# An eight-core adapter, recurrence and mixture kernel: products into an unused bank in the last block, and a third spare place for half a weight set

## The chip, the cores and the metric

The kernel runs as one program on the 8 cores of one Trainium2 chip, four cores on each of two dies. Each core has its own TensorE (PE), VectorE (DVE), ScalarE (ACT), GpSimd (POOL), a SyncE queue (SP) that issues DMAs, and 16 DMA engines. The metric is the device time of one execution in microseconds, that of the slowest core. Three runs of the kernel before gave 1168.38, 1169.54 and 1170.57 us; the median is 1169.54.

## What is computed

`x` is 4 sequences of 512 tokens of 256 numbers. Four residual layers follow one another:

```python
x = x + L0_ffn(L0_cond(x, cond))   # low-rank conditioned projection, then a top-2 mixture of 8 small experts
x = x + L1_ffn(L1_cond(x, cond))   # an LSTM over the 512 tokens, then 2 shared + 8 routed experts, 256 -> 1024 -> 256
x = x + L2_ffn(L2_cond(x, cond))   # tanh(x W_ih + h W_hh), then a top-2 mixture of 8 experts, 256 -> 256
x = x + L3_ffn(L3_cond(x, cond))   # conditioned adapter, then a shared and 8 gated experts, the best one for chosen tokens
```

The part that can't be spread over tokens is the recurrence of layer 1:

```python
h_bar = xp_t + prev_h @ Wh
i, f, o = (sigmoid(h_bar[:, k*H:(k+1)*H]) for k in range(3)); g = tanh(h_bar[:, 3*H:4*H])
next_c = f * prev_c + i * g
next_h = o * tanh(next_c)
```

## The kernel before

Two cores share a sequence. Both run the whole recurrence of 512 steps for it; everything behind the recurrence is done for one's own half of the tokens. Each float32 operand of a product is kept as a sum of two float16 tiles, high and low, so that a product is three matmuls.

**Three stretches of time.** In the opening a core computes layer 0 and the inputs of the recurrence (`first`, parts `("tile", i)`), and splits the large weights: 12 sets (10 experts of layer 1, the experts of layer 2, the experts of layer 3), each in two halves of 1 MB, are written in float16 to `split_weights` in HBM. Then the recurrence runs. The tokens are cut into three windows, (0, 230), (230, 386) and (386, 512); as soon as one is through the recurrence, its block (`chunk(q)`) is worked through. Blocks 0 and 1 are cut into slots (`chunk_plan`), and one slot's work is put between two steps (`slot()` calls `step(t)`), on each engine in the same order. The third block, q = 2, has 63 tokens of one's own, and no step is left to put it between: it runs alone after the recurrence.

**The stages of a block.** `uT` (transpose the states), `log1` (gate logits), `xnT` (transpose the normalised rows), `up` and `down` for the experts 0 to 9 with the gates (`g1T`, `gate1`, `bias1`, `rT`) between expert 0 and its `down`; then `z2`, `sum1T`, `log2` and `exp2` for 8 experts; `x3T`, `mid`, `y3T`, `log3`, `shared` and `hid3` for 8 experts; `nT`, `outs` and `out3` for 8 experts. The order is that of the plan, on every engine. Products go to the PSUM banks `DP` (three, in turn) and `AP` (two, in turn); `d_wait` and `a_wait` wait until the bank is free. The three banks `LGA`, `LGB` and `LGO` hold the gates of the recurrence and are not used after it.

**The weight sets.** A set e has place(q, e): six places `EW[half][0..5]`, and in the third block two more: `RESIDENT_PLACE`, over resident weights that are not needed after the last tile of the opening, and `INPUTS_PLACE`, over the recurrence's inputs `XP`, free after its last step. In the third block the sets 0 to 7 have the places 0 to 7 and the sets 8 to 11 the places 0 to 3 again. `USES` counts how often a place was filled, and `before(q, e)` names the set that was in it. SP issues the loads set by set, the half for `up` first, and waits ahead of each until the place is free: half 0 after the last `up` of the set that was there, half 1 after its `down`. SP's queue is in order, so a load whose place is free can stand behind one that is not. The output rows of block q-1 are issued behind the loads of block q (`rows_out`).

**How TensorE waits for a set.** `loaded(half, e)` waits on the semaphore of the place and the half for 16 increments for each load, 32 in the resident place, which takes two DMAs.

Of the kernel before, what the change touches and what calls it, by code (L numbers as in the profile page):

```python
# [18 lines left out]
T = 512  # L19
# [6 lines left out]
NQ = len(WINDOWS)  # L26
NOWN = sum(OWN)
TILES = T // P
E = 8
# [10 lines left out]

NB, SPLIT_NB = 6, 3

RESIDENT_PLACE, INPUTS_PLACE = NB, NB + 1
# [250 lines left out]
def before(q, e):  # L294

    at, k = USES[q, e]
    return next((x for x in USES if USES[x] == (at, k - 1)), (-1, 0))
# [18 lines left out]
def adaln_lstm_moe(nc, a, out, split):  # L316
    with ExitStack() as ctx:
# [86 lines left out]
        w_in = [[sem(f"w_in{h}{i}") for i in range(NB + 2)] for h in range(2)]  # L404
# [37 lines left out]
        def place(q, e):  # L442
            return USES[q, e][0]

        def loads(q, e):
            return USES[q, e][1] + (place(q, e) >= SPLIT_NB)

        def load_count(q, e):
            return 16 * loads(q, e) * (2 if place(q, e) == RESIDENT_PLACE else 1)
# [9 lines left out]
        def ew(half, q, e, at, n):  # L459
            hi, lo = set_half(half, place(q, e))  # L460
# [57 lines left out]
        def _(sp):  # L518
# [68 lines left out]
            def half_set(q, e, half):  # L587
                at = place(q, e)
                if at == RESIDENT_PLACE:
                    for dst, part in zip(set_half(half, at), range(2)):  # L590
                        sp.dma_start(dst, split[e, half, :, part * HW:(part + 1) * HW]).then_inc(w_in[half][at], 8 * 2)
# [7 lines left out]

            for q in range(NQ):  # L600
                for e in range(SPLIT_NB if q == 0 else 0, NEW):

                    if place(q, e) == RESIDENT_PLACE:
                        sp.wait_ge(d_fill, d_at(("tile", TILES - 1), "xp", GC - 1) + 1)
                    if place(q, e) == INPUTS_PLACE:
                        sp.wait_ge(l_pre[2], T)
                    q0, e0 = before(q, e)
                    part = ("chunk", q0)
                    if q0 >= 0 and e0 >= NE1:
                        sp.wait_ge(d_fill, d_at(part, "exp2" if e0 == NE1 else "hid3", E - 1) + 1)  # L610
                    elif q0 >= 0:
# [1424 lines left out]
```

## Time and profile before

| | us |
|---|---|
| median of three runs | 1169.54 |
| the profiled execution | 1168.25 |
| its slowest core (6), from the first to the last instruction | 1166.2 |
| its fastest core (1) | 1154.1 |
| TensorE matmuls busy, core 6 | 1047.8 |
| VectorE busy, core 6 | 876.6 |
| ScalarE busy, core 6 | 578.9 |

On core 6 the last step of the recurrence ends at about 1071 us; the third block takes the rest. The profile is a recording of one execution, with the core that took longest on the page. "PEclk" is the TensorE clock that was granted, as a share of full speed: 0.50 is 1.2 GHz, 1.00 is 2.4 GHz. "DMA share" is the busy share of the core's 16 DMA engines. The idle time of an engine is put down to what ended it; "issue" means that the profile shows nothing it waited for. Matmul durations are modelled; the time from start to start says more of a stream of them.

### The profile page before, as it was taken

What the parts mean: (1) busy time and instruction counts of PE and PEld (TensorE: products, weight loads), DVE (VectorE), ACT (ScalarE), POOL (GpSimd) and SP (SyncE); (2) the same over time, 40 slices, a digit from 0 to 9 for tenths busy, and PEclk for the clock granted to TensorE, in tenths of its full rate; (3) what the DMA queues carried; (4) which work ended last, traced back from release to release, by engine and by line L of the source; (5) the groups of instructions that cost most, each with busy time, mean ns of one, the idle gap of its engine ahead of it and who ended that gap; (6) DMA issues with size and microseconds to landing.
All of it is one profiled execution on the core that took longest, in us unless ns stands there. A gap on an engine that the chain in (4) does not pass through costs nothing.

```text
span 1166.2 us, 56225 instructions; the slowest of 8 cores (1154.1 to 1166.2 us)
## 1 busy us (share of the span) xinstructions
PE 1047.8 (90%) x22273; PEld 947.8 (81%) x22273; DVE 876.6 (75%) x6977; ACT 578.9 (50%) x3226; POOL 22.6 (2%) x41
## 2 busy tenths in 40 slices
PE   7599999999989998889999999998999989998685
PEld 2378888888878887789999998987999988877674
DVE  1688888888888888877777777788777767787355
ACT  1354655565555565545555554434555544334541
POOL 1001000000000200000000000000000000000000
PEclk9655555555555555555555555555555555555987
DMA  9402345455355553372232331110144540133700
GB/s 272 147 4 70 122 149 170 140 165 173 116 185 176 183 175 110 112 273 75 76 148 100 123 147 40 75 67 12 39 152 175 187 161 30 75 105 117 262 34 3
DMA packets 40372, 144.12 MB, mean 124 GB/s; under 512 B 4610, under 2 KB 5282, under 8 KB 31917
## 3 DMA queue, kind: packets, MB, share of 16 engines
q1 hardware_dynamic: 39629, 139.63, 35.2%
q8 instruction: 174, 2.85, 1.0%
q0 software_dynamic: 480, 0.92, 0.3%
q14 instruction: 89, 0.73, 0.2%
HBM read 114.58 MB, written 25.43 MB: 120 GB/s over the span
## 4 chain that ended last, share of the span: by engine, by line
PE 66%; DVE 13%; issue 11%; ACT 7%; DMA 2%; SPq 1%; DVEq 1%; POOL 0%; POOLq 0%
PE DP L1573 12%; PE LGA L1502 9%; PE LGA L1507 8%; PE AP L1573 6%; PE LGB L1507 6%; PE LGB L1502 6%; PE AP L1471 5%; PE LGO L1507 4%; PE LGO L1502 4%; DVE H L983 4%; ACT TC L728 3%; DVE LGO L970 3%; ACT TOG L725 2%; DMA EW<-in_resident 2%; ACT TG L723 1%
## 5 line engine op out<-in xcount | busy, mean ns | idle before, releaser
L723 ACT ACTIVATE TG<-LGA 128x3 f32<-128x3 f32 x512 | 88.5, 173 | 445.7 <-DVE LGA L970 445.4
L1502 PE MATMUL LGA<-H,WL 128*128 128x1 f16 x3072 | 199.9, 167 | 29.7 <-DVE H L983 11.3
L983 DVE SCALAR_TENSOR_TENSOR H<-TOG,TC 128x1 f16<-128x1 f32 x1024 | 144.1, 163 | 80.3 <-ACT TC L728 35.8
L1502 PEld LDWEIGHTS LGA<-H,WL 128*128 128x128 f16 x3072 | 161.2, 105 | 49.3 <-DVE H L983 40.8
L1502 PE MATMUL LGB<-H,WL 128*128 128x1 f16 x3072 | 194.3, 165 | 2.7 <-issue 2.7
L728 ACT ACTIVATE TC<-DC 128x1 f32<-128x1 f32 x1024 | 164.0, 201 | 6.5 <-DVE WORK L975 0.2
L1507 PE MATMUL LGA<-H,WH 128*128 128x2 f16 x3072 | 160.3, 167 | 2.5 <-issue 1.9
L1502 PEld LDWEIGHTS LGB<-H,WL 128*128 128x128 f16 x3072 | 161.3, 104 | 1.0 <-issue 1.0
L1507 PE MATMUL LGB<-H,WH 128*128 128x2 f16 x3072 | 153.0, 165 | 2.2 <-issue 2.2
L975 DVE SCALAR_TENSOR_TENSOR WORK<-TG 128x2 f32<-128x2 f32 x1024 | 139.0, 158 | 6.5
L970 DVE TENSOR_REDUCE LGA<-LGA 128x3 f32<-128x6 f32 x512 | 86.5, 169 | 65.6 <-PE LGA L1507 56.3
L1507 PE MATMUL LGO<-H,WH 128*128 128x2 f16 x2048 | 125.6, 165 | 1.7 <-issue 1.7
L1502 PE MATMUL LGO<-H,WL 128*128 128x1 f16 x2048 | 125.7, 165 | 0.9 <-issue 0.9
L1507 PEld LDWEIGHTS LGA<-H,WH 128*128 128x128 f16 x3072 | 122.0, 105 | 4.7 <-issue 3.8
L1507 PEld LDWEIGHTS LGB<-H,WH 128*128 128x128 f16 x3072 | 121.7, 104 | 2.4 <-issue 2.4
L1515 PE MATMUL LGA<-XP,IDH 128*128 128x6 f16 x512 | 103.0, 201 | 20.7 <-ACT TG L723 11.1
L1573 PE MATMUL AP<-QH,EW 128*128 128x115 f16 (+2 forms) x896 | 119.2, 259 | 2.1 <-issue 2.1
L1573 PE MATMUL DP<-GH,EW 128*128 128x115 f16 (+2 forms) x896 | 118.9, 258 | 0.8 <-DVE GL L1193 0.6
L1515 PEld LDWEIGHTS LGA<-XP,IDH 128*128 128x128 f16 x512 | 79.1, 154 | 44.0 <-ACT TG L723 33.6
L970 DVE TENSOR_REDUCE LGO<-LGO 128x2 f32<-128x4 f32 x512 | 86.7, 169 | 20.4 <-PE LGO L1507 3.1
L1573 PE MATMUL AP<-QL,EW 128*128 128x115 f16 (+2 forms) x448 | 97.9, 257 | 4.1 <-issue 4.1
L1573 PE MATMUL DP<-GL,EW 128*128 128x115 f16 (+2 forms) x448 | 98.2, 258 | 0.2 <-issue 0.2
(307 smaller groups left out, 2641.5 us busy)
## 6 DMA issues: line engine op xcount, KB each, us to landing
EW<-split_weights SPq DMA_DIRECT2D x62, 1024.0 KB, 7.6
EW<-in_stream SPq DMA_DIRECT2D x48, 512.0 KB, 4.2
split_weights<-EW SPq DMA_DIRECT2D x48, 512.0 KB, 5.6
EW<-in_factors SPq DMA_DIRECT2D x32, 256.0 KB, 4.8
EW<-in_factors SPq DMA_DIRECT2D x8, 512.0 KB, 13.0
EW<-in_resident SPq DMA_DIRECT2D x7, 512.0 KB, 14.1
XP<-split_weights SPq DMA_DIRECT2D x2, 1024.0 KB, 6.3
EW<-in_tmpw SPq DMA_DIRECT2D x6, 256.0 KB, 7.7
```

The lines of the kernel that those rows point to most:

```text
L723: A_.activation(TG[:, 4 * c:4 * c + 3], (LGA, LGB)[c][:, 8:11], ACT.Tanh, scale=1.0 / 128).then_inc(l_gate[c], 1)
L725: A_.activation(TOG[:, :], LGO[:, 8:10], ACT.Tanh, scale=1.0 / 128).then_inc(l_gate[2], 1)
L728: A_.activation(TC[:, c:c + 1], DC[:, c:c + 1], ACT.Tanh, scale=0.5).then_inc(l_tanh[c], 1)
L970: V.tensor_reduce(bank[:, 8:8 + m], bank[:, 0:2 * m].rearrange("p (m v) -> p m v", v=2), AX.X, ALU.add).then_inc(summed, 1)
L975: V.scalar_tensor_tensor(WORK[:, 2 * c:2 * c + 2], TG[:, 4 * c:4 * c + 2], 1.0, TG[:, 4 * c + 2:4 * c + 4], ALU.add, ALU.mult, accum_out=D ...
L983: V.scalar_tensor_tensor(h16[:, c, 0:1], TOG[:, c:c + 1], 1.0, TC[:, c:c + 1], ALU.add, ALU.mult).then_inc(l_hi[c], 1)
L1471: ins = PE.matmul(AP_[1][:, b * R + rr:b * R + rr + 1], src[:, b * P:(b + 1) * P], HID[:, C + c:C + c + 1], start=row_ == 0 and b == 0, st ...
L1502: ins = PE.matmul(bank[:, 2 * k:2 * k + 1], wh(WL, c, at + k), h[:, 2 * c:2 * c + 1], start=False, stop=False)
L1507: ins = PE.matmul(bank[:, 2 * k:2 * k + 2], wh(WH, c, at + k), h[:, 2 * c:2 * c + 2], start=False, stop=c == C - 1 and k == m - 1)
L1515: PE.matmul(bank[:, 0:2 * m], IDH[:, :], inputs, start=True, stop=False)
L1573: return PE.matmul(dst, l_, r_, start=start and j == 0, stop=stop and j == 3 * len(terms) - 1)
```

## The change

1. `KEEP_BUSY` names eleven stages of a block and a number for each, 40 in sum. In the third block alone, `keep_busy(stage)` issues so many matmuls of the identity with 512 columns of `DWH` into `LGA`, ahead of the wait of that stage (in `up`, `z2` and `mid` once, at the first product). The results are read by nobody. `uT` first waits until ScalarE has read the last gates from `LGA`.
2. `RECURRENT_PLACE` is a ninth place, for half 0 alone, over the 2048 columns of the recurrent weights. So `place`, `loads`, `load_count` and `before` get the half as an argument. In the third block half 0 of the sets 0 to 8 has the places 0 to 8, and 9 to 11 have 0 to 2; half 1 stays as it was. Half 0 of set 8 waits for the end of the recurrence instead of the `up` of set 0.
3. `LOAD_ORDER` is written out for the third block: set 6 (the resident place) is loaded ahead of the sets 4 and 5, and at the end the order is 8.0, 9.0, 8.1, 10.0, 9.1, 11.0, 10.1, 11.1 (set.half).

```diff
+KEEP_BUSY = {'uT': 4, 'xnT': 3, 'up': 2, 'z2': 4, 'log2': 2, 'x3T': 1, 'mid': 2, 'y3T': 4, 'log3': 2, 'nT': 10, 'outs': 4}
...
-RESIDENT_PLACE, INPUTS_PLACE = NB, NB + 1
+RESIDENT_PLACE, INPUTS_PLACE, RECURRENT_PLACE = NB, NB + 1, NB + 2
...
-            at = (q * NEW + e) % NB if q < NQ - 1 else e % (NB + 2)
-            uses[q, e] = at, held.get(at, 0)
-            held[at] = held.get(at, 0) + 1
+            for half in range(2):
+                at = (q * NEW + e) % NB
+                if q == NQ - 1:
+                    at = e if e < NB + 3 - half else e - (NB + 3 - half)
+                uses[q, e, half] = at, held.get((at, half), 0)
+                held[at, half] = held.get((at, half), 0) + 1
...
+LOAD_ORDER = [[(e, half) for e in range(SPLIT_NB if q == 0 else 0, NEW) for half in range(2)] for q in range(NQ - 1)]
+LOAD_ORDER.append([(e, half) for e in (0, 1, 2, 3, 6, 4, 5, 7) for half in range(2)] +
+                  [(8, 0), (9, 0), (8, 1), (10, 0), (9, 1), (11, 0), (10, 1), (11, 1)])
...
-            if at == RESIDENT_PLACE:
-                o = OFF["Wx_g"] + half * HW
+            if at in (RESIDENT_PLACE, RECURRENT_PLACE):
+                o = OFF["Wx_g"] + half * HW if at == RESIDENT_PLACE else 0
                 return WH[:, o:o + HW], WL[:, o:o + HW]
...
+            def free(q, e, half):
+
+                at, (q0, e0) = place(q, e, half), before(q, e, half)
+                part = ("chunk", q0)
+                if at == RESIDENT_PLACE:
+                    sp.wait_ge(d_fill, d_at(("tile", TILES - 1), "xp", GC - 1) + 1)
+                if at in (INPUTS_PLACE, RECURRENT_PLACE):
+                    sp.wait_ge(l_pre[2], T)
+                if q0 >= 0 and e0 >= NE1:
+                    sp.wait_ge(d_fill, d_at(part, "exp2" if e0 == NE1 else "hid3", E - 1) + 1)
+                elif q0 >= 0 and half == 0:
+                    sp.wait_ge(a_fill, a_at(part, "up", (e0 + 1) * UP - 1) + 1)
+                elif q0 >= 0:
+                    sp.wait_ge(d_fill, d_at(part, "down", e0) + 1)
...
+                for e, half in LOAD_ORDER[q]:
+                    free(q, e, half)
+                    half_set(q, e, half)
...
+                def keep_busy(stage):
+
+                    for _ in range(KEEP_BUSY[stage] if q == NQ - 1 else 0):
+                        PE.matmul(LGA[:, :], IDH[:, :], DWH[:, 0:512], start=True, stop=True)
...
                 def uT(i, j, last):
+                    if q == NQ - 1:
+                        pe.wait_ge(l_gate[0], T)
+                    keep_busy("uT")
                     pe.wait_ge(hs_ready, q + 1)
...
                 def y3T(i, j, last):
                     if j == 0:
                         d_wait(part, "y3T")
+                        keep_busy("y3T")
                         a_low(part, "mid", C - 1)
...
                 def nT(i, j, last):
+                    keep_busy("nT")
                     pe.wait_ge(n_row, q + 1)
```

## Rows read from the trace of the kernel before

**Rows 1.** The page's head, its part 1 (busy us, share, instructions) and part 3.

```profile
span 1166.2 us, 56225 instructions; the slowest of 8 cores (1154.1 to 1166.2 us)
...
PE 1047.8 (90%) x22273; PEld 947.8 (81%) x22273; DVE 876.6 (75%) x6977; ACT 578.9 (50%) x3226; POOL 22.6 (2%) x41
...
q8 instruction: 174, 2.85, 1.0%
```

**Rows 2.** The list of cores: span and mean granted clock.

```profile
core 0: 1165.7 us, clock 0.534
```

**Rows 3.** Stretches, core 6: length, busy us and counts, PEclk, DMA share, GB/s.

```profile
1075.90:1086.80 10.90, 9.88 (x179) 9.05 (x180) 5.43 (x27) 6.05 (x24) 0.00 (x0) 0.67 0.35 132
1086.80:1091.00 4.20, 4.08 (x137) 3.95 (x132) 2.33 (x8) 3.92 (x17) 0.00 (x0) 1.00 0.55 162
1091.00:1098.40 7.40, 3.98 (x127) 3.86 (x127) 2.91 (x10) 4.51 (x18) 0.00 (x0) 1.00 1.00 331
1098.40:1106.60 8.20, 3.98 (x126) 3.89 (x127) 2.62 (x9) 3.80 (x15) 0.00 (x0) 1.00 0.99 351
1106.60:1112.90 6.30, 5.46 (x127) 5.34 (x126) 1.79 (x7) 4.66 (x18) 0.00 (x0) 0.73 0.57 236
1112.90:1123.20 10.30, 9.68 (x298) 9.27 (x298) 5.19 (x18) 7.57 (x31) 0.00 (x0) 1.00 0.02 6
```

**Rows 4.** Timeline of SP's queue, core 6: start, length, DMA issues and their count.

```profile
1070.18 0.86 SPq L594 DMA_DIRECT2D XP<-split_weights  x2
1078.96 15.03 SPq L594 DMA_DIRECT2D EW<-split_weights  x7
...
1099.30 0.32 SPq L594 DMA_DIRECT2D EW<-split_weights  x1
```

**Rows 5.** Timeline of TensorE, core 6: first product after each of six waits.

```profile
1072.31 0.69 PE L1662 MATMUL DP<-IDF,HS 128*63 128x128 f32 x2 [2.16 <-DVE HS L1119]
...
1074.74 0.47 PE L1553 MATMUL DP<-IDF,XN 63*128 63x63 f32 x2 [1.22 <-DVE XN L1146]
...
1124.71 0.21 PE L1573 MATMUL AP<-QH,WL 128*128 128x63 f16 x1 [1.52 <-DVE QL L1202]
...
1138.71 0.21 PE L1792 MATMUL DP<-QL,IDS 128*128 128x63 f16 x1 [1.17 <-DVE ZL L1004]
...
1155.96 0.47 PE L1826 MATMUL AP<-IDF,NTM 63*128 63x63 f32 x2 [4.23 <-DVEq L876]
...
1157.89 0.42 PE L1573 MATMUL DP<-WH,ZL 128*63 128x256 f16 x1 [1.45 <-DVE ZL L1004]
```

**Rows 6.** The same view, products of 256 columns in `out3`.

```profile
1158.11 0.42 PE L1573 MATMUL DP<-WL,ZH 128*63 128x256 f16 x1
...
1161.82 0.27 PE L1573 MATMUL DP<-WL,ZH 128*63 128x256 f16 x1
1161.93 0.27 PE L1573 MATMUL DP<-WH,ZH 128*63 128x256 f16 x1
```

**Rows 7.** Stretches, second and third stage: two of core 0, two of core 2, then core 6.

```profile
1125.30:1135.40 10.10, 9.48 (x58) 7.26 (x58) 6.39 (x23) 0.20 (x1) 0.00 (x0) 0.69 0.00 0
1139.80:1151.10 11.30, 10.95 (x68) 8.27 (x68) 7.91 (x31) 0.41 (x2) 0.00 (x0) 0.76 0.01 2
...
1119.10:1128.10 9.00, 8.10 (x58) 6.37 (x58) 6.37 (x23) 0.20 (x1) 0.00 (x0) 0.84 0.00 0
1132.30:1143.50 11.20, 10.31 (x68) 7.46 (x68) 7.91 (x31) 0.41 (x2) 0.00 (x0) 0.85 0.01 2
...
1126.70:1135.90 9.20, 8.57 (x57) 6.70 (x57) 6.41 (x23) 0.20 (x1) 0.00 (x0) 0.77 0.00 0
```

**Rows 8.** Stretches inside the recurrence, core 6, columns as in rows 3.

```profile
955.40:962.40 7.00, 5.02 (x133) 4.93 (x130) 4.18 (x34) 1.79 (x13) 0.00 (x0) 0.50 0.90 344
962.40:968.20 5.80, 5.28 (x126) 4.76 (x127) 4.61 (x39) 3.23 (x19) 0.00 (x0) 0.50 0.29 119
...
1039.60:1048.30 8.70, 6.28 (x134) 4.81 (x133) 6.94 (x57) 2.86 (x21) 0.70 (x1) 0.50 0.85 289
```

More of the change, by code:

```diff
@@ L284, in uses_of_places, with before @@
         for e in range(NEW):
-            at = (q * NEW + e) % NB if q < NQ - 1 else e % (NB + 2)
-            uses[q, e] = at, held.get(at, 0)
-            held[at] = held.get(at, 0) + 1
+            for half in range(2):
[4 more added lines that the diff above has]
+                held[at, half] = held.get((at, half), 0) + 1
     return uses
 USES = uses_of_places()
-def before(q, e):
-    at, k = USES[q, e]
-    return next((x for x in USES if USES[x] == (at, k - 1)), (-1, 0))
+def before(q, e, half):
+    at, k = USES[q, e, half]
+    return next((x[0:2] for x in USES if x[2] == half and USES[x] == (at, k - 1)), (-1, 0))
+LOAD_ORDER = [[(e, half) for e in range(SPLIT_NB if q == 0 else 0, NEW) for half in range(2)] for q in range(NQ - 1)]
+LOAD_ORDER.append([(e, half) for e in (0, 1, 2, 3, 6, 4, 5, 7) for half in range(2)] +
+                  [(8, 0), (9, 0), (8, 1), (10, 0), (9, 1), (11, 0), (10, 1), (11, 1)])
 class Slots:
@@ L403, in adaln_lstm_moe @@
         split_out = [sem(f"split_out{i}") for i in range(SPLIT_NB)]
[L404 removed]
+        w_in = [[sem(f"w_in{h}{i}") for i in range(NB + 3 - h)] for h in range(2)]
         s_ln, s_lnp, s_lnT, s_ae, s_hc, s_h, s_hd = (
@@ L459, in ew @@
         def ew(half, q, e, at, n):
-            hi, lo = set_half(half, place(q, e))
+            hi, lo = set_half(half, place(q, e, half))
             return hi[:, at:at + n], lo[:, at:at + n]
@@ L587, in half_set @@
             def half_set(q, e, half):
-                at = place(q, e)
-                if at == RESIDENT_PLACE:
+                at = place(q, e, half)
+                if at in (RESIDENT_PLACE, RECURRENT_PLACE):
                     for dst, part in zip(set_half(half, at), range(2)):
-                        sp.dma_start(dst, split[e, half, :, part * HW:(part + 1) * HW]).then_inc(w_in[half][at], 8 * 2)
+                        sp.dma_start(dst, split[e, half, :, part * HW:(part + 1) * HW]).then_inc(w_in[half][at], 16)
                     return
@@ L598, in rows_out @@
                 sp.dma_start(out[OWN_AT[q]:OWN_AT[q] + OWN[q], :], RW[q][0:OWN[q], :]).then_inc(st_out, 16)
-            for q in range(NQ):
[L601 to L611, printed above, removed]
-                        sp.wait_ge(a_fill, a_at(part, "up", (e0 + 1) * UP - 1) + 1)
-                    half_set(q, e, 0)
-                    if 0 <= e0 < NE1 and q0 >= 0:
-                        sp.wait_ge(d_fill, d_at(part, "down", e0) + 1)
-                    half_set(q, e, 1)
+            def free(q, e, half):
[11 more added lines that the diff above has]
+                    sp.wait_ge(d_fill, d_at(part, "down", e0) + 1)
+            for q in range(NQ):
+                for e, half in LOAD_ORDER[q]:
+                    free(q, e, half)
+                    half_set(q, e, half)
                 if q:
@@ L622, in _ @@
             for half in range(2):
-                for i in range(NB + 2):
-                    q, e = [x for x in USES if USES[x][0] == i][-1]
-                    sp.wait_ge(w_in[half][i], load_count(q, e))
+                for i in range(NB + 3 - half):
+                    q, e, _ = [x for x in USES if USES[x][0] == i and x[2] == half][-1]
+                    sp.wait_ge(w_in[half][i], load_count(q, e, half))
         @block.gpsimd
@@ L1671, in xnT @@
                 def xnT(i, j, last):
+                    keep_busy("xnT")
                     pe.wait_ge(xn_row, q + 1)
@@ L1753, in log2 @@
                 def log2(i, j, last):
+                    keep_busy("log2")
                     bank = d_wait(part, "log2")
@@ L1799, in log3 @@
                     bank = d_wait(part, "log3")
+                    keep_busy("log3")
                     d_done(part, "y3T")
@@ L1830, in outs @@
                     if j == 0:
+                        keep_busy("outs")
                         a_low(part, "nT")
```

22 lines of the change are left out of this document (14 added, 8 removed).

## The prediction

> **What bounds the kernel now.** I read the views in the order of the rows.
>
> The spans come first. The slowest core, 6, spans 1166.2 us, the fastest 1154.1 [rows 1], core 0 1165.7 [rows 2]. The profiled execution took 1168.25 us, 2.05 us above the slowest span and 1.29 us under the median of the runs, 1169.54. I make the sum on core 6 and carry the difference over to the median.
>
> After the last step of the recurrence, at about 1070 us of core 6, nothing is left but the third block's part, and it is serial: some 95 us in which every microsecond of a stage is one of the kernel. The table by stretches says what each of its stages is limited by [rows 3]. Look at three columns: the matmul count, the granted clock and the DMA share. From 1075.9 to 1086.8 TensorE runs at a mean of 0.67, so mostly at 1.2 GHz. From 1086.8 to 1091.0 it does 137 products in 4.2 us at 2.4 GHz (clock 1.00). The next two stretches, also at 1.00, do 127 and 126 products in 7.4 and 8.2 us, with TensorE busy only 3.98 us of each and the DMA share at 1.00 and 0.99. The third does 127 in 6.3 us. Then DMA stops, and 298 products take 10.3 us, which is 4.4 us for 128.
>
> The even counts are the clue. A product is a weight load and a matmul, so 127 products are some 254 instructions. The page counts 22273 matmuls and as many weight loads, and 174 packets and 2.85 MB on the instruction queue [rows 1]: 16.4 KB a packet, and 44546 instructions over 174 are 256 a packet. So TensorE's code comes in blocks of 256 instructions by the same DMA engines that carry the weight sets, and the stretches end where a block ends. While the sets are being loaded a block takes 7.4 to 8.2 us instead of 4.2 to 4.4. The waits in the middle of the experts are waits for code, not for weights.
>
> The waits for other engines come next [rows 5]: 2.16 us before `uT`, 1.22 before `xnT`, 1.52 before `z2`, 1.17 before `y3T`, 4.23 before `nT`, 1.45 before `outs`. They are the places of the new products.
>
> **The change, part by part.**
>
> *The 40 products of 512 columns.* No row has such a product in the tail. In `out3` products of 256 columns start 0.21 us apart before the clock rises and 0.11 us apart after it [rows 6]; twice that is an estimate of 0.43 and 0.22 us for 512. Against the waits, at 1.2 GHz for the first three: `uT` 4 x 0.43 = 1.7 in 2.16; `xnT` 3 x 0.43 = 1.3 in 1.22; at 2.4 GHz `z2` 4 x 0.22 = 0.9 in 1.52, `y3T` 0.9 in 1.17, `nT` 10 x 0.22 = 2.2 in 4.23, `outs` 0.9 in 1.45. The others hold one or two. I take 0.1 us for the sum of overruns: the cover is the DVE, ACT and GpSimd work that ends each wait. If the clock is at 1.2 GHz there the cover is gone in part: `z2` 1.7 against 1.52, `y3T` 1.7 against 1.17, `nT` 4.3 against 4.23, `outs` 1.7 against 1.45, together 1.1 us. The wait of `uT` for the last gate read costs nothing: what is queued behind it on TensorE needs the sum of the halves, which comes later. The products write `LGA`, which nobody reads any more.
>
> *What the clock gives, stage by stage.* In the first microseconds little. The clock would rise some microseconds earlier, but `g1T` waits for VectorE's gates, and then short products and VectorE alternate until down 0. I take 0.3 us, between 0 and 0.8.
> In the second stage I compare cores. From `log2` to the next transposition core 0 takes 10.1 us at a mean clock of 0.69, core 2 takes 9.0 at 0.84, core 6 takes 9.2 at 0.77 [rows 7]. I take 9.0 as the floor: the first three experts fill the three banks of `DP`, and the fourth waits for VectorE's gates whatever the clock. So the stage gives 1.1 us on a core like 0 and 0.2 on core 6.
> In the third stage the same comparison gives nothing: 11.3 us at 0.76 on core 0, 11.2 us at 0.85 on core 2 [rows 7], VectorE's chain sets it. `y3T` and `log3` at 2.4 GHz: 22 products by some 0.02 us, 0.3 us after overlap. In `out3`, VectorE's additions follow right behind TensorE; I take 0.3 us, of 0 to 0.6.
> Sum of the clock on core 6: 0.3 + 0.2 + 0.3 + 0.3 = 1.1 us, less 0.1 for overruns, 1.0. On core 0 it is 1.9. The two spans are within 0.5 us of each other [rows 1, 2], and where the clock rises and falls differs from core to core in one and the same program, so the slowest core is not tied to its own figure: I take 1.6, between 0 (gains and overruns alike 1.1) and 2.5 (core 0, with the upper ends of the first and the last stage, rounded down).
>
> *The half set over the recurrent weights.* The first half of set 8 no longer waits for up 0 (issued at 1078.96); it goes out with set 7 at 1070.2 [rows 4], where TensorE has little to do. Sets 9, 10 and 11 move one place forward on SP's queue, and the first half of 9 takes the hole at 1079. Of the eight transfers from 1078.96 to 1099.30 [rows 4] the last seven stand one behind the other in the stretches with late code; six of them remain. One of 1.05 MB takes 3.1 us at the 331 to 351 GB/s of the two full stretches [rows 3]. So the stretch in which code comes late is 3.1 us shorter. In it 128 products take 7.8 us, outside 4.3: 3.1 x (1 - 4.3/7.8) = 1.4 us. The blocks are whole, though: the block fetched from 1106.6 on, which took 6.3 us, would mostly find the queue empty, for up to 2 us, and the two before start 0.3 us earlier. I take 1.8 us, of 0.5 to 3.5. The output rows of block 1, behind the last load on SP, leave a little earlier or later; nobody waits for them but the end, 60 us away.
>
> Here a rule of the Trainium skill speaks against this term. "Runtime: NRT & Kernel Launch", section "Instruction fetch mechanics", says that code is refilled in blocks of 16 KiB by the sequencer's own DMA queue and that the cost of crossing a boundary is mostly hidden. The packets agree with the block; the two stretches of 7.4 and 8.2 us with 3.98 us of work do not agree with hidden. By the rule this term would be 0.
>
> *Set 6 moves ahead of sets 4 and 5.* Its four transfers of 0.5 MB leave the neighbourhood of 1040 us and follow set 3's last half, at about 960. Both lie in the recurrence, where TensorE's steps are the path. The block from 955.4 to 962.4 took 7.0 us with the DMA share at 0.90, the next one 5.8 with 0.29, and at 1039.6 a block had 8.7 us for its own work, so set 6 cost nothing there [rows 8]. At 960 it meets blocks of 5.8 us, which need code sooner. Bounds: 0, and 8.2 - 5.8 = 2.4 us for one late block. The fetch asked for at 962.4 stands behind the last half of set 3 and the first parts of 6 only; I take 0.4 us, with both ends kept.
>
> **Sum.** -1.6 (clock) - 1.8 (code) + 0.4 (recurrence) = -3.0 us on the slowest core. Against the profiled execution that is 1168.25 - 3.0 = 1165.25; for the median 1169.54 - 3.0 = 1166.5 us.
>
> **The rivals.**
> *Covered*: what TensorE gains is waited for elsewhere. For it speaks the third stage, whose 11.2 and 11.3 us don't depend on the clock [rows 7], against it the 1.1 us of the second stage. The clock gives 0.4, the code term shrinks to its low end 0.5, the recurrence gives 0.4 back: 1169.0 us. The Trainium skill's rule above has its place here: with no code term the sum is 1.6 - 0.4 = 1.2, so 1168.3 us.
> *The recurrence waits for code* (slower): set 6 behind set 3 near 960 us makes two blocks late, each by up to 2.4 us, 4.8 us in all; it decides against the change once the two cost more than the 3.4 us that the rest gives, so from 1.7 us each. With the clock's gain halved (0.8) and the code term at 1.4: 1169.5 + 4.8 - 2.2 = 1172.1 us. For it: 955.4 to 962.4. Against it: no block near 1040 was late.
> *More of the late blocks go*: with one transfer less, block boundaries and queue fall so that one of the stretches of 7.4 and 8.2 us drops to 4.4, another 3.4 us of the 7.8 (7.8 - 4.4), and the clock gives 2.5 instead of 1.6: 1166.5 - 3.4 - 0.9 = 1162.2 us.
> That the products do not hold the clock at all is in *covered*; it would leave 1.8 - 0.4 - 1.1 = 0.3 us.
>
> **How the numbers follow.** Forecast (1166.5): 0.50, of which a tenth may end within 0.2% of before. Covered: 0.24. Recurrence waits: 0.14. More blocks go: 0.12. A difference of 0.2% (2.3 us) is about what a measurement can tell from none here. Faster by more: 0.45 + 0.12 = 0.57; within: 0.24 + 0.05 = 0.29; slower: 0.14. Range: the bounds of the terms give -2.5 - 3.5 = -6.0 at one end, which is 1163.5, and 0 - 0.5 + 2.4 = +1.9 at the other, 1171.4. To reach 8 in 10 it goes past the better rival, to 1162.0, and stops at 1171.0, short of the slower one.
>
> **What would show it.** In the table by stretches after: clock 1.00 from `z2` to the end of `hid3` on all cores; the stage from `log2` to the transposition at 9.0 us on every core and the third stage unchanged at 11.2; the idle time before `z2`, `y3T`, `nT` and `outs` smaller, but their start relative to `xnT` not later. DMA busy in the tail ending some 3 us earlier than 1110, two stretches of 7 to 8 us with some 128 products left, the third shorter. Near 960 us one step of the recurrence up to 2.4 us longer; none at 1045. I would be wrong if the three late blocks stayed as long as they are, or if the steps near 960 grew by more than 2 us.

## The result and the profile after

The kernel after takes 1166.08 us (median of 8 runs, 1165.00 to 1168.84) against 1168.73 of the kernel before on the same chip (8 runs, 1166.99 to 1170.57). The ratio is 0.9976, with a 95% interval of 0.9966 to 0.9985. The forecast was 1166.5 us, from a median before of 1169.54: 3.0 us less, where 2.65 were measured, and inside the range of 1162.0 to 1171.0.

First the page of the kernel after (head, part 1, instruction queue), to be read beside [rows 1]. There are 38 more matmuls on record (some records of the 40 are missing), and one packet of code more.

```profile
span 1164.4 us, 56301 instructions; the slowest of 8 cores (1154.4 to 1164.4 us)
PE 1051.8 (90%) x22311; PEld 943.8 (81%) x22311; DVE 876.9 (75%) x6977; ACT 578.5 (50%) x3226; POOL 22.8 (2%) x41
...
q8 instruction: 175, 2.87, 1.0%
```

Where the time went shows better in stretches than in the total. I took the start times of a few marks from the traces (steps of the recurrence, the sum of the halves that starts the third block, its last `down` product, the first product of `log2`, that of `log3`, the transposition `nT`, the end) and averaged each stretch over the 8 cores of the profiled execution, in us. Which core is last changes from run to run, so the mean of the cores is the steadier reading.

| kernel | steps 386 to 450 | steps 450 to 475 | start to last down | to log2 | log2 to log3 | log3 to nT | nT to end | whole third block |
|---|---|---|---|---|---|---|---|---|
| before | 132.2 | 51.2 | 50.8 | 3.6 | 14.0 | 15.6 | 10.2 | 94.3 |
| after | 132.0 | 53.2 | 48.1 | 3.6 | 12.9 | 15.5 | 9.9 | 89.9 |

The third block is 4.3 us shorter, the recurrence 1.8 us longer. The net of the two is near the forecast, but neither size is. The prediction named as a sign of being wrong that the steps near 960 us grow by more than 2 us; 51.2 to 53.2 is at the edge of it.

**The third block.** Stretches of core 2, the slowest one after, with columns as in [rows 3]. The cuts lie where blocks of code end.

```profile
1078.50:1089.40 10.90, 9.76 (x163) 8.39 (x162) 5.66 (x28) 5.48 (x22) 0.04 (x1) 0.66 0.79 283
1089.40:1094.10 4.70, 4.39 (x145) 4.27 (x143) 2.22 (x9) 4.30 (x18) 0.00 (x0) 1.00 0.59 171
1094.10:1101.15 7.05, 3.96 (x127) 3.84 (x128) 3.09 (x11) 4.74 (x19) 0.00 (x0) 1.00 1.00 328
1101.15:1108.10 6.95, 3.99 (x128) 3.87 (x128) 2.04 (x7) 3.81 (x15) 0.00 (x0) 1.00 0.98 364
1108.10:1112.65 4.55, 4.00 (x127) 3.88 (x127) 2.04 (x7) 3.69 (x15) 0.00 (x0) 1.00 0.43 176
1112.65:1122.60 9.95, 9.30 (x293) 9.00 (x294) 5.31 (x19) 8.21 (x33) 0.00 (x0) 1.00 0.03 6
1126.00:1135.20 9.20, 7.00 (x58) 5.51 (x58) 6.63 (x24) 0.38 (x2) 0.00 (x0) 1.00 0.01 2
1138.40:1149.80 11.40, 8.99 (x82) 6.46 (x78) 7.52 (x31) 0.69 (x3) 0.00 (x0) 1.00 0.00 1
```

Beside [rows 3] two things differ. Two blocks of code are still late, 7.05 and 6.95 us where 7.4 and 8.2 stood, and the third takes 4.55 us instead of 6.3. And the granted clock, which was 0.69 to 0.84 in the second stage and 0.76 to 0.85 in the third [rows 7], is 1.00 in both; on all 8 cores it is 1.00 from `z2` to `nT`. The second stage takes 9.2 us now at 1.00, as on core 6 at 0.77.

The waits in TensorE's timeline, core 2, to be read beside [rows 5]; the first line is the new products ahead of `uT`.

```profile
1073.43 1.89 PE L1669 MATMUL LGA<-DWH,IDH 128*128 128x512 f16 x4 [0.28 <-ACT TG L736]
...
1124.70 0.19 PE L1586 MATMUL AP<-QH,WL 128*128 128x63 f16 x1 [0.66 <-DVE QL L1215]
...
1138.14 0.20 PE L1822 MATMUL DP<-QL,IDS 128*128 128x63 f16 x1 [0.22 <-DVE ZL L1017]
...
1154.85 0.33 PE L1858 MATMUL AP<-IDF,NTM 63*128 63x63 f32 x2 [1.96 <-DVEq L889]
...
1156.64 0.30 PE L1586 MATMUL DP<-WH,ZL 128*63 128x256 f16 x1 [0.49 <-DVE ZL L1017]
```

The waits before `z2`, `y3T`, `nT` and `outs` were 1.52, 1.17, 4.23 and 1.45 us and are now 0.66, 0.22, 1.96 and 0.49. In these four places the products fill the difference and leave a rest. Ahead of the experts they leave none: `up` starts 4.55 us after the block's start on core 2, and 4.42 on core 6 before.

**The recurrence.** SP's queue on core 2, near 960 us. Set 3's last half is followed at once by the four transfers of set 6.

```profile
955.04 6.41 SPq L605 DMA_DIRECT2D EW<-split_weights  x3
961.50 1.32 SPq L602 DMA_DIRECT2D WH<-split_weights  x1
962.86 0.43 SPq L602 DMA_DIRECT2D WL<-split_weights  x1
963.33 0.57 SPq L602 DMA_DIRECT2D WH<-split_weights  x1
963.95 0.44 SPq L602 DMA_DIRECT2D WL<-split_weights  x1
```

The three code blocks there, beside [rows 8], and the instructions that ended the waits of the first two, from TensorE's timeline:

```profile
956.70:963.88 7.18, 5.02 (x131) 4.79 (x129) 4.26 (x34) 1.70 (x12) 0.00 (x0) 0.50 0.79 294
963.88:971.31 7.43, 5.45 (x127) 4.85 (x127) 4.92 (x41) 3.47 (x21) 0.00 (x0) 0.50 0.98 341
971.31:977.40 6.09, 5.81 (x125) 5.33 (x126) 4.28 (x44) 1.79 (x14) 0.00 (x0) 0.50 0.21 86
```

```profile
963.88 0.24 PE L1520 MATMUL LGB<-H,WH 128*128 128x2 f16 x3 [2.16 <-issue]
971.32 0.24 PE L1520 MATMUL LGO<-H,WH 128*128 128x2 f16 x3 [1.51 <-issue]
```

The block that took 5.8 us at a DMA share of 0.29 [rows 8] takes 7.43 us at 0.98. "issue" means that TensorE waited for nothing that the profile shows. Over the 8 cores step 460 (from the first product of one step to that of the next) takes 3.83 us on the mean, against 2.23 before.

### The profile page after: what moved, and what is told of

The parts are those of the page before. It is cut to its first block, busy times and chain, and to the rows that moved or that the text cites. A ratio compares the mean times of both kernels' runs of the same rounds, so it can differ in the third digit from the quotient of the medians.

```text
span 1164.4 us, 56301 instructions; the slowest of 8 cores (1154.4 to 1164.4 us)
## 1 busy us (share of the span) xinstructions
PE 1051.8 (90%) x22311; PEld 943.8 (81%) x22311; DVE 876.9 (75%) x6977; ACT 578.5 (50%) x3226; POOL 22.8 (2%) x41
## 4 chain that ended last, share of the span: by engine, by line
PE 66%; DVE 13%; issue 11%; ACT 6%; DMA 1%; SPq 1%; DVEq 1%; POOL 0%; POOLq 0%
PE DP L1586 12%; PE LGA L1515 9%; PE LGA L1520 8%; PE AP L1586 6%; PE LGB L1520 6%; PE LGB L1515 6%; PE AP L1484 4%; PE LGO L1520 4%; PE LGO L1515 4%; DVE H L996 4%; ACT TC L741 3%; DVE LGO L983 3%; ACT TOG L738 2%; DMA EW<-in_resident 1%; ACT TG L736 1%
## 5 line engine op out<-in xcount | busy, mean ns | idle before, releaser
L1515 PEld LDWEIGHTS LGA<-H,WL 128*128 128x128 f16 x3072 | 161.3, 105 | 48.8 <-DVE H L996 40.3
L1586 PE MATMUL AP<-QH,EW 128*128 128x115 f16 (+2 forms) x864 | 116.8, 261 | 0.9 <-issue 0.9
L738 ACT ACTIVATE TOG<-LGO 128x2 f32<-128x2 f32 x512 | 88.1, 172 | 22.2 <-DVE LGO L983 5.9
```

The costliest lines, as they stand in the source:

```text
L738: A_.activation(TOG[:, :], LGO[:, 8:10], ACT.Tanh, scale=1.0 / 128).then_inc(l_gate[2], 1)
L1515: ins = PE.matmul(bank[:, 2 * k:2 * k + 1], wh(WL, c, at + k), h[:, 2 * c:2 * c + 1], start=False, stop=False)
L1586: return PE.matmul(dst, l_, r_, start=start and j == 0, stop=stop and j == 3 * len(terms) - 1)
```

## The experiments

Each line of the table is one kernel: its time as the median of the slowest core with the number of runs, the ratio to the kernel before on the same chip, and the mean of all 8 cores over those runs with its standard error. The runs of before give 1161.5 ± 0.2 by that mean beside the first four kernels, 1161.9 ± 0.2 beside the next four, 1162.0 ± 0.2 beside the next three and 1162.3 ± 0.3 beside the last. The kernel after has 1159.5 ± 0.3, from the runs of the result, which were taken apart from these.

| kernel | us (runs) | ratio, 95% interval | mean of the cores |
|---|---|---|---|
| products_only | 1167.57 (12) | 0.9999, 0.9986 to 1.0011 | 1160.6 ± 0.3 |
| loads_only | 1166.98 (12) | 0.9986, 0.9974 to 0.9999 | 1160.5 ± 0.3 |
| six_moved_only | 1170.45 (12) | 1.0014, 1.0004 to 1.0023 | 1162.9 ± 0.3 |
| six_in_turn | 1166.02 (9) | 0.9978, 0.9966 to 0.9989 | 1157.8 ± 0.4 |
| no_late_loads | 1158.99 (5) | 0.9913, 0.9900 to 0.9927 | 1152.7 ± 0.4 |
| half_pieces | 1166.54 (12) | 0.9980, 0.9972 to 0.9989 | 1159.1 ± 0.2 |
| half_pieces_all | 1177.32 (6) | 1.0061, 1.0040 to 1.0083 | 1169.4 ± 0.5 |
| late_products | 1164.17 (6) | 0.9963, 0.9948 to 0.9977 | 1158.0 ± 0.2 |
| late_eleven | 1167.12 (12) | 0.9981, 0.9970 to 0.9992 | 1159.5 ± 0.2 |
| staggered | 1160.32 (6) | 0.9925, 0.9904 to 0.9946 | 1154.2 ± 0.4 |
| staggered_eleven | 1160.98 (6) | 0.9925, 0.9909 to 0.9941 | 1154.4 ± 0.5 |
| eleven_behind | 1157.03 (5) | 0.9898, 0.9881 to 0.9915 | 1151.1 ± 0.5 |

And the stretches, as in the first table:

| kernel | steps 386 to 450 | steps 450 to 475 | start to last down | log2 to log3 | log3 to nT | nT to end | whole third block |
|---|---|---|---|---|---|---|---|
| products_only | 131.8 | 51.1 | 51.5 | 12.9 | 15.5 | 9.7 | 93.2 |
| loads_only | 131.7 | 52.8 | 48.8 | 13.6 | 15.6 | 10.2 | 91.9 |
| six_moved_only | 131.7 | 51.9 | 50.5 | 14.1 | 15.6 | 10.2 | 94.1 |
| six_in_turn | 130.7 | 51.8 | 48.0 | 12.9 | 15.5 | 9.8 | 89.8 |
| no_late_loads | 131.1 | 51.1 | 42.9 | 12.9 | 15.5 | 9.8 | 84.7 |
| half_pieces | 131.4 | 51.1 | 50.7 | 12.9 | 15.5 | 9.9 | 92.6 |
| half_pieces_all | 136.9 | 52.7 | 49.8 | 12.9 | 15.5 | 10.0 | 91.7 |
| late_products | 131.0 | 51.4 | 48.8 | 12.9 | 15.5 | 9.9 | 90.7 |
| late_eleven | 131.2 | 51.1 | 45.9 | 18.2 | 15.5 | 9.7 | 92.9 |
| staggered | 128.0 | 49.7 | 49.8 | 12.9 | 15.5 | 9.7 | 91.5 |
| staggered_eleven | 128.6 | 49.3 | 46.3 | 18.2 | 15.5 | 9.7 | 93.2 |
| eleven_behind | 128.2 | 49.0 | 47.3 | 12.9 | 15.5 | 9.9 | 89.1 |

Each row is one execution. Ten of the fourteen kernels in the two tables (all but half_pieces_all and those with staggered loads) do the same up to step 450, and there they spread from 130.7 to 132.2 us; from 450 to 475, those with set 6 in its old place spread from 51.1 to 51.8. Up to the last `down`, a difference of less than about 1 us in one stretch says little; behind it the rows repeat better (log2 to log3: 12.9 us in nine of these kernels).

### The parts of the change, one at a time

**products_only** is the kernel before with the products alone.

```diff
+KEEP_BUSY = {'uT': 4, 'xnT': 3, 'up': 2, 'z2': 4, 'log2': 2, 'x3T': 1, 'mid': 2, 'y3T': 4, 'log3': 2, 'nT': 10, 'outs': 4}
...
+                keep_busy("uT")
```

> The kernel before with the 40 products and nothing else: places and order of the loads as before. In the trace of the changed kernel the stages from z2 on are 1.9 to 3.5 us shorter on a core than before, and the experts 1.5 to 2.8 us. Theory (late code): the products own what lies behind the experts, the transfers own most of what lies in them. Expected: -3.0 us against before, so about 1165.7; the stages from z2 on 2 to 3.5 us shorter, the recurrence as before, and the late blocks of 7 to 8 us in the experts unchanged. Rival (the clock does it all): -4.7 us, the whole gain of the tail, about 1164.0, with the experts shorter too. Rival (covered): within 1 us of before.

The expected -3.0 us was missed: the slowest core shows nothing (0.9999), which is the rival "covered", and the mean of the cores 1.0 us less. The stages behind the experts gave what the clock was counted for: log2 to log3 1.1 us, log3 to `nT` 0.1, `nT` to the end 0.5. But the experts took 51.5 us instead of 50.8. The nine products ahead of `up` put `up` 0.1 us later (4.51 us after the block's start instead of 4.42, mean of the cores); the rest of that loss is more idle time in the middle of the experts, where the late blocks are. They did not stay unchanged, as had been expected.

**loads_only** is the kernel after without the products.

```diff
-KEEP_BUSY = {'uT': 4, 'xnT': 3, 'up': 2, 'z2': 4, 'log2': 2, 'x3T': 1, 'mid': 2, 'y3T': 4, 'log3': 2, 'nT': 10, 'outs': 4}
+KEEP_BUSY = dict.fromkeys(('uT', 'xnT', 'up', 'z2', 'log2', 'x3T', 'mid', 'y3T', 'log3', 'nT', 'outs'), 0)
```

> The changed kernel without the 40 products. Theory (late code): the tail shorter by 1.5 to 2.5 us, in the experts alone, since the stretch in which DMA is busy ends 3 us earlier; and the recurrence longer by 2.0 us, as in the changed kernel (0.7 to 3.2 us from step 450 on, by core). Expected: 1168.5 us, no difference from before to be measured. Rival (the clock does it all): tail as before, recurrence 2.0 longer, 1170.7 us. Rival (the extra time in the recurrence is chance of the run): 1166.5.

The experts give 2.0 us, and steps 450 to 475 take back 1.6, as expected; the time is 1166.98 us against 1168.08 of before beside it, where no difference was expected. Step 460 has 3.83 us here too, so the long step belongs to the loads and not to the products.

**six_moved_only** is the kernel before with nothing but the place of set 6 in the order.

```diff
...
+LOAD_ORDER.append([(e, half) for e in (0, 1, 2, 3, 6, 4, 5, 7, 8, 9, 10, 11) for half in range(2)])
```

> The kernel before with one thing: set 6 loaded ahead of the sets 4 and 5. Theory (code comes late in the recurrence while set 6 follows set 3): +2.0 us, 1170.7. The steps near 960 us longer by 1 to 3 us in sum, TensorE idle in them with nothing that the profile names. Rival: no difference, 1168.7, as in the term of 0.4 us that I had taken.

It is slower: 1.0014, with an interval that leaves out 1, and 1.4 us by the mean of the cores. Step 460 takes 3.00 us on the mean (2.23 before, and 2.11 to 2.37 in every kernel with set 6 in its old place). The expected +2.0 us was met in direction and nearly in size (1170.45 us; its ratio makes +1.6), but the steps near 960 us grew by 0.8 us in the trace and not by 1 to 3.

**six_in_turn** is the kernel after with set 6 back behind set 5.

```diff
-LOAD_ORDER.append([(e, half) for e in (0, 1, 2, 3, 6, 4, 5, 7) for half in range(2)] +
+LOAD_ORDER.append([(e, half) for e in (0, 1, 2, 3, 4, 5, 6, 7) for half in range(2)] +
```

> The changed kernel with set 6 loaded in its turn, behind set 5, instead of ahead of 4 and 5. Theory: the move of set 6 costs what the recurrence of the changed kernel is longer, 2.0 us on the mean of the cores from step 450 on, and gives nothing elsewhere. Expected: 1164.1 us, 2.0 under the changed kernel, with the stretch from step 450 to the tail back at 125 to 126.5 us (127 to 128.4 in the changed kernel) and the tail at 89.4 to 90.9 us. Rival (the longer recurrence has another cause): the same time as the changed kernel, 1166.1.

By the slowest core the expectation was missed: 1166.02 us, as the kernel after. By the mean of the cores it is 1.7 us ahead of it (1157.8 against 1159.5), and its trace shows why. Core 2, the same blocks of code:

```profile
948.50:954.93 6.43, 5.24 (x136) 5.15 (x134) 4.37 (x38) 1.99 (x14) 0.00 (x0) 0.50 0.92 341
954.93:960.90 5.97, 5.49 (x132) 4.97 (x133) 4.82 (x41) 3.23 (x19) 0.00 (x0) 0.50 0.37 154
```

The second block takes 5.97 us instead of 7.43, and step 460 is back at 2.11 us. So the long step comes and goes with the place of set 6. That the slowest core did not follow in these runs I can't explain; its error is about 0.5 us in each of the two kernels, so 1.7 would have had to show in part. The three parts add up on the mean of the cores: -1.0 for the products, -2.4 for the places (loads_only less six_moved_only), +1.4 for set 6, together -2.0; measured -2.0 with the runs of before at 1161.5.

### Is it the code that is late?

**no_late_loads** leaves the eight half sets of the sets 8 to 11 out of the third block, and TensorE no longer waits for them. The products read what the places hold, so the output is another.

```diff
                 for e, half in LOAD_ORDER[q]:
+                    if q == NQ - 1 and e > 7:
+                        continue
                     free(q, e, half)
...
```

> This is the kernel six_in_turn with the loads of the sets 8 to 11 of the third block left out; TensorE computes the same products with what the places hold, so the output is another. My theory is that the idle microseconds inside the experts (two of 3.0 and 3.1 us on core 2 of the kernel after) are waits for a block of TensorE's code while weight sets are in flight. Then without these loads both are gone: the stretch from the start of the third block to the last down product falls from 48.0 us (mean of the cores) to some 42.5, and the time from 1166.0 to 1160.5. Rival: TensorE stops there for another reason that was only coincident with the loads (an operand's second half, a bank): the stretch stays at 48.0 and the time at 1166.0, within 1 us.

The prediction's reading stands: 1158.99 us, and the experts take 42.9 us, not 48.0. The idle gaps of over 0.35 us inside them sum to 0.4 us on the mean of the cores, from 4.9. The gaps are those of TensorE between the first and the last `down` product. Four stretches of core 6:

```profile
1086.80:1091.10 4.30, 4.30 (x142) 4.30 (x139) 2.04 (x7) 3.78 (x15) 0.00 (x0) 0.96 0.01 4
1091.10:1095.40 4.30, 4.26 (x138) 4.12 (x135) 2.33 (x9) 4.05 (x18) 0.00 (x0) 1.00 0.01 4
1095.40:1099.80 4.40, 4.36 (x142) 4.24 (x138) 2.61 (x9) 4.13 (x17) 0.00 (x0) 1.00 0.02 6
1099.80:1104.10 4.30, 4.21 (x134) 4.02 (x131) 2.06 (x8) 4.05 (x18) 0.00 (x0) 1.00 0.02 4
```

With no transfer beside them, blocks of 127 products pass in some 4 us without a stop. That is also the most that moving these eight loads could win in the experts: 5.1 us.

This run takes away the waits for weights too, so it does not by itself tell a wait for code from one for weights. The traces do. The products that end the two long stops on core 2 after:

```profile
1101.15 0.20 PE L1586 MATMUL DP<-GL,EW 128*128 128x63 f16 x1 [3.09 <-issue]
...
1108.08 0.20 PE L1586 MATMUL DP<-GH,EW 128*128 128x63 f16 x1 [2.96 <-issue]
```

Their records name no semaphore that they wait for. And in TensorE's recorded stream they are the instructions 43196 and 43452; on core 6 before the long stops end at 43196 and 43451, at other products, since 18 instructions now stand ahead of the experts. All stops of over 0.6 us without a semaphore in the experts, on every core of both, end at one of four places some 256 instructions apart. So no product, bank or set is what is waited for. Last, the packets of code themselves are in the trace. In the 1.0 us from 1098.8 of core 2 after:

```profile
q8 instruction: 1, 0.02, 5.8%
```

This packet starts at 1098.82 us and lands at 1099.75, and 1.40 us later the stop is over. The next starts at 1105.86, lands at 1106.79, and the stop ends 1.29 us later. Over the 8 cores of before and after, 111 stops of over 0.6 us without a semaphore lie between steps 386 and 450 and in the experts; each ends 1.06 to 1.59 us behind the landing of a packet of code. The packet takes no longer beside the loads (0.93 us for both) than without them (median 1.08 us in this block of no_late_loads): what is late is its start.

**half_pieces** issues the sets 7 to 11 of the third block as two DMAs of half the columns each, **half_pieces_all** does so with every load. Both stand on six_in_turn.

```diff
+        def parted(q, e):
+            return q == NQ - 1 and e > 6
...
-                if at in (RESIDENT_PLACE, RECURRENT_PLACE):
+                if at in (RESIDENT_PLACE, RECURRENT_PLACE) or parted(q, e):
```

In half_pieces_all, `parted` is `q > 0 or e >= SPLIT_NB`.

> This is six_in_turn with the half sets of the sets 7 to 11 of the third block issued as two DMAs each, of half the columns, so rows of 4 KB in the place of 8 KB; bytes and order are the same. The stretch beside set 6, which goes in such halves anyway, showed no late step. Theory A: how late a block of code comes hangs on the size of the rows that stand ahead of it in the 16 DMA engines; with rows of half the size the wait halves: from two of 3 us to two of 1.5, so 1163.0 us. Theory B: it hangs on the bytes alone that stand ahead of it: the same 1166.0 us within 1, perhaps 0.3 more for the additional issues on SP's queue.

> This is half_pieces with every load of a half set, in all three blocks, as two DMAs of half the columns. Inside the recurrence some blocks of code come late too (7.0 us in the place of 5.8). Theory A (the size of the rows): 3.0 us less in the tail, and the late steps of the recurrence shrink, some 3 us over all loads: 1160.0 us. Theory B (bytes alone): 1166.0 us within 1.

Theory A fell. By its time half_pieces is what theory B expected, 1166.54 us against 1166.02; but the mean of the cores is 1.3 us longer, and in the trace the experts took 2.7 us more (50.7 against 48.0). In half_pieces_all theory B fell too: 6.2 us more between steps 386 and 450 (136.9 against 130.7), and 11.3 us in all. These are waits for code: the stops of over 0.6 us without a semaphore sum to 10.0 us on the mean of the cores between steps 386 and 450, and to 3.7 in six_in_turn. The bytes and the work are the same; compare core 6 of half_pieces_all with core 2 of late_products, steps 386 to 450:

```profile
817.94:956.82 138.88, 124.54 (x3131) 122.00 (x3132) 97.59 (x854) 76.54 (x440) 1.27 (x2) 0.50 0.38 123
```

```profile
810.79:942.76 131.97, 124.28 (x3131) 121.92 (x3132) 97.52 (x853) 76.42 (x440) 1.26 (x2) 0.50 0.36 132
```

TensorE is busy as long, and the DMA share is nearly the same; the 6.9 us are waits in between. The Trainium skill ("DMA: Bandwidth & Descriptors", section "Queues, rings and completion order") says that a DMA engine serves its queues in turn, a packet of several descriptors at a time. By that alone smaller rows should put fewer bytes ahead of a block of code; half_pieces_all disagrees, by 11.3 us. Whether it is the number of rows or that of the transfers in flight was not told apart.

### Which of the products are worth having?

**late_products** is six_in_turn without the first nine products.

```diff
-KEEP_BUSY = {'uT': 4, 'xnT': 3, 'up': 2, 'z2': 4, 'log2': 2, 'x3T': 1, 'mid': 2, 'y3T': 4, 'log3': 2, 'nT': 10, 'outs': 4}
+KEEP_BUSY = {'uT': 0, 'xnT': 0, 'up': 0, 'z2': 4, 'log2': 2, 'x3T': 1, 'mid': 2, 'y3T': 4, 'log3': 2, 'nT': 10, 'outs': 4}
```

> This is six_in_turn without the 9 products ahead of uT, xnT and up; the 31 from z2 on stay. Theory: the first nine bring the clock up no earlier, since products and transpositions alternate with VectorE until the first down, but are 18 instructions more ahead of the late blocks, which is 0.3 us of code at 4.2 us for 256: same within 0.5, 1165.7 us. Rival: they do bring 2.4 GHz to the first 15 us of the block: without them the start is 0.5 to 1 us longer, 1166.8 us, and the granted clock falls at 3 to 8 us on more cores.

1164.17 us, 1.8 below six_in_turn, but with the mean of the cores the same (1158.0 and 1157.8). So the time shows no gain from the first nine, and whether they cost anything stays open. The theory that they bring the clock up no earlier is refuted by the traces. In the six kernels with them the granted clock first rose to 1.00 at most 8.2 us after the block's start on all 48 cores; in the eight without, on 43 of 64 cores it rose only at 15.4 to 17.5 us. The first `down` product starts at 11.6 us with them and at 11.8 without, on the mean.

### Moving the transfers instead

**late_eleven** is late_products with set 11 held back until the last `down`.

```diff
                 elif q0 >= 0:
                     sp.wait_ge(d_fill, d_at(part, "down", e0) + 1)
+                if q == NQ - 1 and e == NE1 + 1:
+                    sp.wait_ge(d_fill, d_at(("chunk", q), "down", NE1 - 1) + 1)
```

> This is late_products, and the two halves of set 11 (used by hid3 from about 65 us after the start of the block) are issued after the last down product, at about 48 us, in the place of 22 to 28 us. With no late loads at all 5.1 us of the experts stretch went. Theory (every transfer in the stretch holds back the code of the experts): two of the eight transfers leave, 6.2 us of DMA; the second late block (30.3 to 33.2 us on core 2) shrinks or goes, so 2.5 us less in the experts; beside the second stage, where some 58 matmuls take 9 us, the transfers cost nothing: 1161.7 us. Rival: the code then comes late in the second stage, or hid3 waits for its set; what the experts gain is given back: 1164.2 us within 0.7, with the stretch from the last down product to log3 longer by 2 us.

The expected 1161.7 us was missed, at 1167.12. The experts gave 2.9 us, about as expected, and the second stage took 5.3 back. The line is in TensorE's timeline, core 0, behind `log2`:

```profile
1127.96 0.39 PE L1588 MATMUL DP<-EW,ZL 128*63 128x256 f16 x1 [5.71 <-issue]
```

This was a fault of my edit, and no effect of code: in the order of SP's queue 11.0 stands ahead of 10.1, so the wait held back the second half of the set that `exp2` needs. "issue" stands here too, for a wait for weights: the profile does not name a transfer that ended it. What tells the two apart is that this product does wait for a semaphore, and that it is the first product of a stage.

**staggered** is late_products with a wait for a step of the recurrence ahead of one of two loads that went out together.

```diff
+AFTER_STEP = {(1, 4, 1): 352, (1, 5, 1): 374, (1, 7, 0): 406, (1, 8, 0): 413, (1, 9, 0): 419, (1, 10, 0): 426, (1, 11, 0): 432,
+              (2, 0, 0): 439, (2, 1, 0): 445, (2, 2, 0): 451, (2, 3, 0): 457, (2, 3, 1): 460, (2, 4, 1): 478, (2, 5, 1): 500,
+              (2, 6, 0): 503, (2, 6, 1): 506}
...
+                if (q, e, half) in AFTER_STEP:
+                    sp.wait_ge(l_pre[2], AFTER_STEP[q, e, half])
```

> This is late_products, and inside the recurrence from step 349 on the loads that go out two halves at a time wait for a step of the recurrence each, so that one half of 1 MB goes out some three steps (5.8 us) after the other, in blocks 1 and 2. In late_products each such pair between steps 394 and 458 has one step of 2.6 to 3.6 us in the place of 1.9. Theory: a block of code is late when it is asked for while 2 MB stand ahead of it; behind 1 MB alone it has its 5.8 us: the long steps go, some 6 us in sum, 1158.2 us. Rival: every transfer costs its own 0.5 us of lateness, wherever it is put: two small delays in the place of one large, 1164.2 us within 0.7, and the tail the same.

It gives 3.9 us (the mean of the cores 3.8): 3.0 between steps 386 and 450 and 1.8 from 450 to 475, of which the experts, at 49.8 us, take 0.9 back. Core 2, steps 386 to 450, beside the line of late_products above:

```profile
813.26:940.83 127.57, 123.91 (x3132) 121.69 (x3133) 97.74 (x853) 76.59 (x440) 1.27 (x2) 0.50 0.38 133
```

The same bytes and the same work, in 4.4 us less. Counting between steps 386 and 475 those that are over 0.3 us longer than the shortest record of the same step in the traces of eleven of these kernels, before has 9.5 a core, 9.1 us in sum; after 10.5 and 11.1 us; late_products 8.9 and 8.2 us; staggered 3.9 and 3.4 us. The remaining ones lie around the steps 408 and 421 (2.86 and 2.68 us on the mean). So the rival "every transfer costs its own" is out; of the expected 6 us two thirds came. That the experts take 0.9 us more is within the spread of single executions, and its cause stays open.

**staggered_eleven** is both edits, with the fault of late_eleven still in it.

> This is both edits together, staggered and late_eleven. If both theories hold, the two gains lie in different stretches and add: 1155.7 us. If the staggered pairs give nothing and set 11 does, 1161.7 us; if neither, 1164.2 us.

The expected 1155.7 us was missed, at 1160.98, for the reason known from late_eleven. The two stretches behave as in the kernels with one edit: 128.6 us between steps 386 and 450, 46.3 in the experts, and 18.2 from log2 to log3.

**eleven_behind** mends the order.

```diff
-                  [(8, 0), (9, 0), (8, 1), (10, 0), (9, 1), (11, 0), (10, 1), (11, 1)])
+                  [(8, 0), (9, 0), (8, 1), (10, 0), (9, 1), (10, 1), (11, 0), (11, 1)])
```

> This is staggered_eleven with one change in the order of SP's queue: the second half of set 10 goes out ahead of the first half of set 11, which waits for the last down product. In late_eleven and staggered_eleven it stood behind that wait, so exp2 waited 5.7 us for it (core 0 of late_eleven: idle from 50.6 to 56.3 us after the start of the block). Theory: with set 10 in its old turn the second stage is back at 12.9 us (from 18.2) and the experts keep most of the 3.5 us that they gained over staggered (46.25 against 49.75), of which the returned transfer of 1 MB takes perhaps 0.7: 1160.3 - 2.8 = 1157.5 us. Rival: the transfer of 10.1 brings the second late block back, or set 11, now beside the second stage, holds back its code: 1160.3 us within 0.7.

Met: 1157.03 us, 1.0% under the kernel before and the fastest that computes everything. Core 5, the slowest of the profiled execution: the two late blocks of the experts, then two stretches from the end of the experts (last `down` at 1112.34) to near the end of the second stage, with the transfers of set 11 beside them.

```profile
1084.90:1091.97 7.07, 3.98 (x128) 3.86 (x128) 2.72 (x10) 4.28 (x17) 0.00 (x0) 1.00 1.00 309
1091.97:1098.00 6.03, 3.98 (x126) 3.88 (x127) 2.62 (x9) 3.80 (x15) 0.00 (x0) 1.00 0.58 221
1111.70:1117.50 5.80, 4.51 (x67) 3.33 (x64) 2.79 (x14) 1.51 (x6) 0.00 (x0) 1.00 0.38 138
1117.50:1126.00 8.50, 6.40 (x49) 4.36 (x48) 5.73 (x17) 0.30 (x2) 0.00 (x0) 1.00 0.42 164
```

From 1111.70 on, 2 MB are loaded, and log2 to log3 still takes 12.9 us: code is used slowly there (67 and 49 products in 5.8 and 8.5 us), so no stop shows.

## Why the prediction was right, and where it was not

**What bounds the kernel.** Right. That the stops of the experts are waits for code behind the weight transfers was read from even counts of instructions; no_late_loads shows that the transfers are the cause, and the landings of the packets, some 1.4 us ahead of the end of each stop, show that code is what they hold up. The rule of the Trainium skill that was weighed against it ("Runtime: NRT & Kernel Launch", section "Instruction fetch mechanics": the crossing is mostly hidden) fits no_late_loads, where no block stops in the experts. Beside full queues the trace disagrees, by 5.1 us in the experts alone.

**The products' overrun, 0.1 us.** Right. `up` starts 0.05 to 0.1 us later on the mean of the cores, `z2` is in its place (1.71 us from the last `down` in both), and the waits behind the experts keep a rest of 0.22 to 1.96 us.

**The clock, -1.6 us.** Right. log2 to log3 went from 13.2 to 14.6 us by core to 12.9 us on every core, so it no longer hangs on the clock; the mean gave 1.1. log3 to `nT` gave 0.1 and `nT` to the end 0.3 (0.5 in products_only). Together 1.5 to 1.7. For the start 0.3 us was counted, and the first `down` product starts 0.2 us earlier (11.5 us after the block's start, 11.7 before), though `up` starts later. But the floor of 9.0 us for the second stage, read from core 2, was not reached: 9.2 us at clock 1.00.

**The code, -1.8 us.** The mechanism is right, and the size was right alone and too small in the kernel after: the experts give 2.0 us in loads_only and 2.7 in the kernel after, of which some 0.2 is the earlier first `down`, against 50.8 before. The third late block went to 4.55 us, as forecast; the two others became 0.35 and 1.25 us shorter (core 2 after against core 6 before), which the term counted at 0.3 each. That products and places together give more in the experts (-2.7) than apart (+0.7 and -2.0) was not foreseen. The 1.4 us between the two is near the spread of single executions. It can come from where the blocks end, but no run moved the block ends alone, so this stays open.

**Set 6, +0.4 us.** This is the step that failed. The prediction had both ends, 0 and 2.4 us, and took a value near the lower one, since the fetch "stands behind the last half of set 3 and the first parts of 6 only". Instead one more block is late, by most of the bound of 2.4 us: steps 450 to 475 take 2.0 us more in the kernel after, 1.6 in loads_only, 0.7 in six_moved_only, and 1.4 to 1.7 us of the mean time go with the edit. The rival "the recurrence waits for code" is therefore half true: one further block is late and not two (that of 955.4 to 962.4 was late before too), and at 1.4 to 2.0 us it stands below the 3.4 us at which that rival would decide.

**The sum.** 3.0 us forecast and 2.65 measured. That it came so near is in part luck, because two errors offset each other: some 0.7 to 0.9 us too little was counted for the code, and 1.0 to 1.6 too little for set 6. With six_in_turn's order the mean of the cores is 1.7 us below that of the kernel after.

## What to carry to other kernels

Instructions are a transfer too: where an engine has straight code and stops with nothing to wait for ("issue") at even distances, divide the instructions by the packets of the instruction queue and look at the DMA share beside the stops. Then check two things: that the instruction behind the stop waits for no semaphore, and that a packet of the instruction queue lands shortly ahead of its end. A load is then not free because its data is early. What helped here was to issue large loads one at a time, some three steps (5.8 us) apart, and to move them to a stretch in which code is used slowly. Two such moves (staggered and eleven_behind) brought some 7 us on top of late_products, against 2.65 for the whole change.

## What was unexpected of the hardware

- Rows of 4 KB in the place of 8 KB, with the same bytes, made the waits for code longer, and the kernel by 11.3 us from six_in_turn to half_pieces_all.
- Two loads of 1 MB that go out some 6 us apart, and not together, cost the recurrence 4.8 us less over the nine such pairs between the steps 403 and 458, at nearly the same DMA share (0.36 and 0.38 between steps 386 and 450).
- A packet of 16 KB of code takes about 1 us (median from the start of the third block to `log2`: 0.96 us in before, 1.08 in no_late_loads) whether loads stand beside it or not; it starts late. TensorE goes on 1.06 to 1.59 us after it has landed.
- The clock can stay at 2.4 GHz over a wait for code of 3.09 us (core 2 after, stretch from 1094.10, clock 1.00); on core 6 after, it was 0.73 in the stretch behind one of 3.0 us, and that block took 6.40 us in which TensorE was busy for 5.49 of them:

```profile
1091.40:1098.70 7.30, 4.30 (x138) 4.12 (x134) 3.45 (x12) 5.17 (x21) 0.00 (x0) 1.00 1.00 334
1098.70:1105.10 6.40, 5.49 (x128) 5.38 (x128) 2.02 (x7) 3.91 (x15) 0.00 (x0) 0.73 0.99 384
1105.10:1109.65 4.55, 4.01 (x127) 3.89 (x128) 2.08 (x9) 3.69 (x15) 0.00 (x0) 1.00 0.50 203
```
